# Graph attention and graph convolution on one core: the last head's output steps reordered, diagonal work taken out of the prologue, one cast moved to VectorE

### What is the reference?

```python
h = relu(layernorm(x))
a = maximum(adj, eye)
q, k, v = h @ Wq[i], h @ Wk[i], h @ Wv[i]              # for each head i
scores = q @ k.T / 8 + 0.01 * eye - 1e16 * (1 - a)
x = x + sum_i softmax(scores_i) @ v_i @ Wo[i]
h = relu(layernorm(x))
dis = (adj.sum(axis=1) + 1e-8) ** -0.5
x = x + (dis[:, None] * adj * dis[None, :]) @ h @ W1.T + b1
```

### What was edited?

The prologue no longer computes the diagonal of the mask tiles; adj's own diagonal is loaded by a DMA of 2048 single elements in the last head's step 19. The transposed masks alternate between two PSUM buffers. GpSimd's second pair of copies in head 0's packing waits for VectorE's copies. In the last head VectorE, not ScalarE, makes the high part of each row tile's probabilities. The last two row tiles are weighed two steps later; the heads kept in DRAM and x are loaded back at other steps; the first three splits are spread over steps 13 to 15, each into one of six places instead of four; the masks' restoring is spread over single steps and block 0 is restored in the loop; a group's normalisation is cut into two halves and a high part in three successive steps; three aggregation groups instead of four stand in the loop, at other steps, and those behind it have another order.

```diff
--- before.py
+++ after.py
@@ -107,7 +107,7 @@
 
         return [r for r in range(RT) if ROW_STEP[r] + stage == g]
 
-    LATER = {}
+    LATER = {RT - 2: 2, RT - 1: 2}
 
     def weigh_step(r):
 
@@ -134,16 +134,15 @@
 
     def splits_at(s):
 
-        if s == OUT_STEP - 1:
-            return range(OUT_AHEAD)
-        return [k for k in range(OUT_AHEAD, NT) if OUT_STEP + k - OUT_AHEAD == s]
+        return [k for k in range(NT) if OUT_STEP + k - OUT_AHEAD == s]
 
     def out_index(s):
 
         return s - OUT_STEP if OUT_STEP <= s < OUT_STEP + NT else None
 
-    RESTORE = {9: [(2, 0)], 10: [(2, 1)], 11: [(2, 2)], 12: [(2, 3)], 19: [(3, 0), (3, 1)], 20: [(3, 2), (3, 3)]}
-    RESTORE_DIAG = {18: 2, 22: 3}
+    RESTORE = {9: (2, 0), 10: (2, 1), 11: (2, 2), 12: (2, 3), 20: (3, 0), 23: (3, 1), 26: (3, 2), 27: (3, 3),
+               28: (0, 0), 29: (0, 1), 30: (0, 2), 31: (0, 3)}
+    RESTORE_DIAG = {24: 2, 27: 3}
 
     def pool_step(s):
         return s % 2 == 0
@@ -153,6 +152,7 @@
         return n // 2 + 1
 
     adj_rows = adj.rearrange("(t p) m -> t p m", p=P)
+    adj_ends = bass.AP(tensor=adj.tensor, offset=0, ap=[[N + 1, P], [(N + 1) * P, NT], [1, 1]])
     x_rows = x.rearrange("(t p) d -> p t d", p=P)
     out_rows = out.rearrange("(t p) d -> p t d", p=P)
     mask_dram = nc.dram_tensor("mask_rows", (NT, P, N), bf16, kind="Internal").ap()
@@ -182,7 +182,6 @@
         wv = sb("wv", [P, 2, KT, HK], fp16)
         work = sb("work", [P, 16 * 1024], fp32)
         head_out = sb("head_out", [P, NT, KD], fp32)
-        diag_junk = sb("diag_junk", [P, P], bf16)
         id32 = sb("id32", [P, P], fp32)
         id16 = sb("id16", [P, P], fp16)
         idb = sb("idb", [P, P], bf16)
@@ -293,7 +292,14 @@
             k = OUT_ORDER.index(t)
             return (kept_first if k < 8 else kept_last)[:, k % 8:k % 8 + tiles, OLD:HK]
         free_masks = masks[:, 4:6, :].rearrange("p t n -> p (t n)").bitcast(fp16)
-        def o_parts(k): return free_masks[:, 2 * HK * (k % OUT_BUFS):2 * HK * (k % OUT_BUFS + 1)]
+        first_parts = masks[:, 0, :].bitcast(fp16)
+
+        def o_parts(k):
+
+            if k < 2:
+                return first_parts[:, 2 * HK * k:2 * HK * (k + 1)]
+            return free_masks[:, 2 * HK * ((k - 2) % OUT_BUFS):2 * HK * ((k - 2) % OUT_BUFS + 1)]
+
         def ot_sb(t): return (split_hi if t % 2 == 0 else split_lo)[:, :]
 
         def g_f(g): return work[:, 1024 * (g % 2):1024 * (g % 2) + 1024]
@@ -323,6 +329,8 @@
         def wo_ps(k): return aux_ps[k % 2][:, 1, 0:D]
         w1_ps = aux_ps[1][:, 1, :]
 
+        def mask_ps(c, half): return (scores_ps if c % 2 == 0 else acc_ps)[:, half, :].bitcast(bf16)
+
         def group_ps(g):
 
             return (scores_flat, flat(aux_ps[0]), flat(aux_ps[1]), flat(acc_ps))[g]
@@ -343,13 +351,14 @@
 
         w_loaded = sem("w_loaded")
         late_loaded = sem("late_loaded")
+        diag_loaded = sem("diag_loaded")
         x_parts = [sem(f"x_parts{i}") for i in range(4)]
         rows_loaded = [sem(f"rows_loaded{i}") for i in range(NA)]
         mask_loaded = [sem(f"mask_loaded{i}") for i in range(STREAMS)]
         mask_stored = [sem(f"mask_stored{i}") for i in range(NM)]
         adj_turned = [sem(f"adj_turned{i}") for i in range(CB0)]
         head_stored = [sem(f"head_stored{i}") for i in range(NB)]
-        heads_again = [sem(f"heads_again{i}") for i in range(2)]
+        heads_again = [sem(f"heads_again{i}") for i in range(NB)]
         resident_stored = sem("resident_stored")
         x_again = [sem(f"x_again{b}") for b in range(NB)]
         out_stored = sem("out_stored")
@@ -490,7 +499,13 @@
                 b = OUT_ORDER[8 * part + n * TB] // TB
                 sp.wait_ge(head_stored[b], 16 * (H - 1))
                 sp.dma_start(dst[:, n * TB:(n + 1) * TB, 0:OLD], heads_dram[b].rearrange("p t h k -> p t (h k)"))\
-                    .then_inc(heads_again[part], 16)
+                    .then_inc(heads_again[2 * part + n], 16)
+
+            def x_back(n):
+
+                tiles = slice(GROUPS[n] * TB, (GROUPS[n] + 1) * TB)
+                sp.wait_ge(scores_ready, (H - 1) * ST)
+                sp.dma_start(x2[:, tiles, :], x_rows[:, tiles, :]).then_inc(x_again[GROUPS[n]], 16)
 
             def store_resident(i):
 
@@ -536,18 +551,22 @@
                         sp.dma_start(w1_in, W1.rearrange("(t p) d -> p t d", p=P)).then_inc(late_loaded, 16)
                         sp.dma_start(bias, b1.rearrange("(a d) -> a d", a=1).to_broadcast([P, D]))\
                             .then_inc(late_loaded, 16)
-                    if h == H - 1 and s in (12, 14, 16, 18):
-                        b = GROUPS[(s - 12) // 2]
-                        sp.wait_ge(scores_ready, (H - 1) * ST)
-                        sp.dma_start(x2[:, b * TB:(b + 1) * TB, :], x_rows[:, b * TB:(b + 1) * TB, :])\
-                            .then_inc(x_again[b], 16)
-                    if h == H - 1 and s in (7, 9):
-                        heads_back(kept_first, 0, (s - 7) // 2)
-                    if h == H - 1 and s == 15:
+                    if h == H - 1 and s in (1, 4):
+                        sp.wait_ge(aux_done, job("value", H - 1, 0) + 1)
+                        heads_back(kept_first, 0, s // 4)
+                    if h == H - 1 and s == 6:
+                        x_back(0)
+                    if h == H - 1 and s == 19:
+                        x_back(1)
                         sp.wait_ge(aux_done, ROWS_DONE)
                         sp.wait_ge(resident_stored, 16 * len(RESIDENT))
-                    if h == H - 1 and s in (15, 17):
-                        heads_back(kept_last, 1, (s - 15) // 2)
+                        sp.wait_ge(ot_filled, 2)
+                        heads_back(kept_last, 1, 0)
+                        x_back(2)
+                        heads_back(kept_last, 1, 1)
+                        x_back(3)
+                        sp.dma_start(adj_diag.rearrange("p (t o) -> p t o", o=1), adj_ends,
+                                     allow_slow_non_contiguous=True).then_inc(diag_loaded, 16)
 
             sp.wait_ge(row_weighed, RT)
             for t in range(NR):
@@ -590,6 +609,8 @@
 
                 cols = slice(i * HALF, (i + 1) * HALF)
                 pool.wait_ge(aux_done, job("proj", 0, i) + 1)
+                if i == 1:
+                    pool.wait_ge(packs_ready, 2)
                 g_.tensor_copy(qB(0)[0:64, cols], split_hi[0:64, :]).then_inc(packs_half, 1)
                 g_.tensor_copy(kB(0)[0:64, cols], split_lo[64:128, :]).then_inc(packs_half, 1)
 
@@ -608,15 +629,15 @@
                     n = h * ST + s
                     if h < H - 1 and s == 5:
                         pool.wait_ge(packs_ready, 2 * h + 4)
+                    for k in splits_at(s - 1) if h == H - 1 else ():
+                        pool.wait_ge(o_hi_ready, k + 1)
+                        g_.tensor_tensor(o_parts(k)[:, HK:2 * HK], kept(k), o_parts(k)[:, 0:HK],
+                                         ALU.subtract).then_inc(o_lo_pool, 1)
                     for r in rows_at(n, TO_LOW):
                         row_low(r)
                     if s < ST and pool_step(s):
                         pool.wait_ge(hi_done, n + 1)
                         g_.tensor_tensor(prob_lo(n), prob(s), prob_hi(n), ALU.subtract).then_inc(lo_pool, 1)
-                    for k in splits_at(s) if h == H - 1 else ():
-                        pool.wait_ge(o_hi_ready, k + 1)
-                        g_.tensor_tensor(o_parts(k)[:, HK:2 * HK], kept(k), o_parts(k)[:, 0:HK],
-                                         ALU.subtract).then_inc(o_lo_pool, 1)
 
             pool.wait_ge(late_loaded, 48)
             for n in range(NB):
@@ -648,7 +669,7 @@
 
                 act.wait_ge(maskT_filled, 2 * c + 1)
                 a.activation(mask_T[:, 0:MP, c * P:(c + 1) * P],
-                             scores_ps[:, 0, :].bitcast(bf16).rearrange("p (m q) -> p m q", q=P), ACT.Copy)\
+                             mask_ps(c, 0).rearrange("p (m q) -> p m q", q=P), ACT.Copy)\
                     .then_inc(maskT_act, 1)
 
             def row_probabilities(r):
@@ -701,16 +722,21 @@
                 act.wait_ge(var_ready, 4 + n)
                 a.activation(root[:, cols], ve[:, cols], ACT.Sqrt).then_inc(root_ready, 1)
 
-            def normalise(n):
-
-                act.wait_ge(rstd_ready, 3 + n)
-                if n >= 2:
-                    act.wait_ge(g_ready, n - 1)
-                for u in range(TB):
+            def normalise(n, half):
+
+                if half == 0:
+                    act.wait_ge(rstd_ready, 3 + n)
+                    if n >= 2:
+                        act.wait_ge(g_ready, n - 1)
+                for u in (2 * half, 2 * half + 1):
                     k = GROUPS[n] * TB + u
                     last = a.activation(g_f(n)[:, u * D:(u + 1) * D], x2[:, k, :], ACT.Relu,
                                         bias=shift[:, k:k + 1], scale=rstd[:, k:k + 1])
```

(79 more changed lines are left out.)

### Where does the old version spend its time?

The page is one execution under the profiler, slowest core; times in us unless marked ns, Lnnn a source line. Parts: engine busy times, 40 slices in busy tenths (PEclk is TensorE's granted clock), DMA queues, the critical chain, the costliest instruction groups (busy, mean ns, idle before and its releaser), DMA issues.

```text
span 815.5 us, 22579 instructions
## 1 busy us (share of the span) xinstructions
PE 729.8 (89%) x9486; PEld 468.0 (57%) x9572; DVE 640.5 (79%) x1212; ACT 593.0 (73%) x558; POOL 460.0 (56%) x233
## 2 busy tenths in 40 slices
PE   2557789999999999999999999999999987788998
PEld 1333357565655666576556566755565655655456
DVE  7797888888789888988888788889888868665602
ACT  5876688888877888788788878888888989245110
POOL 1110566767666766686666767676767788534100
PEclk9879999999999999999999999999999989899999
DMA  9997889999989999999999999999999999890002
GB/s 277 386 421 280 254 174 188 212 188 216 205 188 193 217 205 195 202 205 208 209 190 208 205 197 199 203 207 190 244 209 209 217 216 194 178 187 21 1 27 78
DMA packets 335557, 163.10 MB, mean 200 GB/s; under 512 B 308960, under 2 KB 318048, under 8 KB 333408
## 3 DMA queue, kind: packets, MB, share of 16 engines
q1 hardware_dynamic: 335456, 161.65, 90.6%
HBM read 70.65 MB, written 14.16 MB: 104 GB/s over the span
## 4 chain that ended last, share of the span: by engine, by line
PE 59%; DVE 20%; issue 6%; DMA 5%; ACT 3%; POOL 3%; SPq 3%; DVEq 0%; ACTq 0%; POOLq 0%
DVE work L914 6%; PE aux_ps L1191 5%; PE aux_ps L1172 5%; PE aux_ps L1205 5%; DMA work<-work 4%; PE scores_ps L1278 4%; PE scores_ps L1279 4%; PE aux_ps L1209 4%; PE aux_ps L1347 3%; DVE aux_ps L897 3%; PE acc_ps L1247 3%; PE acc_ps L1245 3%; PE acc_ps L1246 3%; POOL work L586 3%; PE scores_ps L1280 3%
## 5 line engine op out<-in xcount | busy, mean ns | idle before, releaser
L586 POOL TENSOR_TENSOR work<-work 128x1024 f16<-128x1024 f32 x128 | 272.8, 2150 | 47.9 <-DMA work<-work 39.1
L615 POOL TENSOR_TENSOR work<-work 128x1024 f16<-128x1024 f32 x64 | 148.6, 2322 | 142.0 <-ACT work L733 141.9
L729 ACT ACTIVATE work<-scores_ps 128x1024 f32<-128x1024 f32 x128 | 130.3, 1018 | 98.1 <-PE scores_ps L1280 88.6
L897 DVE CUSTOM_DVE_ANT_0 aux_ps<-aux_ps,masks 128x1024 f32<-128x1024 f32 x120 | 146.7, 1233 | 44.8 <-PE aux_ps L1191 44.5
L914 DVE CUSTOM_DVE_ANT_0 work<-aux_ps,masks 128x1024 f32<-128x1024 f32 x128 | 155.9, 1218 | 19.6 <-POOL work L586 10.6
L733 ACT ACTIVATE work<-work 128x1024 f16<-128x1024 f32 x128 | 135.3, 1057 | 11.6
L657 ACT ACTIVATE work<-work,row_shift 128x2048 f32<-128x2048 f32 x64 | 127.1, 1987 | 0.0
L1301 PE MATMUL acc_ps<-values,work 128*128 128x65 f16 x1024 | 120.5, 193 | 5.2 <-DVE work L1087 3.6
L666 ACT ACTIVATE work<-work 128x2048 f16<-128x2048 f32 x64 | 121.2, 1894 | 0.0
L1305 PE MATMUL acc_ps<-values,work 128*128 128x65 f16 x1024 | 120.9, 196 | 0.0
L1303 PE MATMUL acc_ps<-values,work 128*128 128x64 f16 x1024 | 120.2, 193 | 0.0
(11 more groups left out here) (167 smaller groups left out, 1384.8 us busy)
## 6 DMA issues: line engine op xcount, KB each, us to landing
masks<-mask_rows SPq DMA_DIRECT2D x83, 512.0 KB, 4.4
work<-in_adj_dram SPq DMA_DIRECT2D x16, 1024.0 KB, 9.4
mask_rows<-packs SPq DMA_DIRECT2D x8, 512.0 KB, 6.8
mask_rows<-masks SPq DMA_DIRECT2D x8, 512.0 KB, 6.6
packs<-split_lo SPq DMA_DIRECT2D x28, 128.0 KB, 2.6
heads_kept<-head_out SPq DMA_DIRECT2D x28, 128.0 KB, 4.3
work<-work SPq DMA_TRANSPOSE x192, 4.4
work<-in_x_dram SPq DMA_DIRECT2D x4, 512.0 KB, 5.4
```

What stands on the lines that cost most here:

```text
L586: g_.tensor_tensor(row_lo_sb[:, cols], row_prob(r)[:, cols], row_hi_sb(r)[:, cols], ALU.subtract).then_inc(row_lo, 1)
L615: g_.tensor_tensor(prob_lo(n), prob(s), prob_hi(n), ALU.subtract).then_inc(lo_pool, 1)
L729: a.activation(prob(s), scores_flat, ACT.Exp).then_inc(exp_done, 1)
L897: v.tensor_tensor_reduce(out=aux_flat(n), in0=aux_flat(n), in1=rows[:, half * HALF:(half + 1) * HALF], scale=1.0, scalar=-3e38, op0=ALU.ad ...
```

### How long did it take before?

| what | value |
|---|---|
| median of 3 runs | 820.81 us (812.98 to 822.93) |
| time of the profiled execution | 817.28 us |
| its span | 815.5 us |
| PE / PEld busy | 729.8 us (89%) / 468.0 us (57%) |
| DVE / ACT / POOL busy | 640.5 us (79%) / 593.0 us (73%) / 460.0 us (56%) |
| chain that ended last | PE 59%, DVE 20%, issue 6%, DMA 5%, ACT 3%, POOL 3%, SPq 3% |
| granted TensorE clock, mean | 0.971 of full speed |

### What did the forecast say?

TensorE was taken to bound the kernel through the heads, with no engine full in the changed stages. 820.8 - 5 (prologue) - 6 - 3 (output steps) + 2 (last head) = 809 us, expected between 798 and 821.

### What happened to the run time?

Change in run time: +0.93%.

The changed kernel takes 827.31 us (median of 4 runs, 824.48 to 828.45) beside 820.12 us for the kernel before: a ratio of 1.0093, 95% interval 1.0056 to 1.0129. It is slower by 0.9%, where 1.4% faster was forecast. A second sample on another chip gave 828.99 us beside 819.04 us, a ratio of 1.0156 (1.0103 to 1.0209). The ratios rest on all the runs of both kernels and differ a little from the quotients of the medians. The profiled execution took 826.7 us, its span 824.6 us.

The account below looks back on a forecast made before the run.

Parts of the forecast that it names:

- The first step that failed: Last head: ScalarE loses eight casts of 1.90 us, VectorE gains them at 1.7 to 5.6 us each; counted plus 2 us.
- The second step that failed: Output steps: minus 6 us from halved normalisations, minus 3 us from a closer start, nothing for the moved aggregation group.
- The closer start: Output steps: later weighing of the last two row tiles and earlier heads let them start closer; minus 3 us.
- The 6 us: Output steps: three normalisations in halves, high part later, let evictions pass between; 2 us each, minus 6 us.
- The moved group: One aggregation group moves behind the loop, where TensorE is the gapless chain; costs there what it frees before.
- The prologue: Start, to about 72 us: less VectorE mask work and a second transpose buffer; together minus 5 us.
- the 7 us on VectorE: Prologue: sixteen diagonal reductions with waits, about 0.45 us each; only 4 us counted, as ScalarE awaits adjacency rows until 48 us.
- the transposes' second buffer: Prologue: removes part of the last two round trips between TensorE and ScalarE; 1 us.
- The forecast of the other side: Bunched reloads and 2048 diagonal elements stall twice, about 7 us, casts 5 us each: ends at 830 us; slower given 0.07.

### Why was the prediction wrong?

**The main cause.** The kernel became 0.9% slower because VectorE, and not ScalarE, casts the high part of the row tiles in the last head. With these casts alone put back on ScalarE the changed kernel took 820.85 us beside 818.69 us for the kernel before (ratio 1.0033, interval 0.9997 to 1.0069) instead of 827.31 us (1.0093); on another chip it took 820.5 us with the casts on ScalarE and the old order of the groups behind the loop, and 828.99 us as changed. With the casts alone moved in the kernel before it took 825.67 us, 1.03% more (0.69 to 1.37%). By the medians the casts cost 6.5, 8.5 and 7.0 us in these three comparisons; the first is between two chips, and the second also holds the order of the groups. Everything else in the change together made no difference that can be measured, where 14 us (1.7%) less were forecast for it: the interval of 0.9997 to 1.0069 leaves no room for that. So two steps of the prediction failed, by about as much each: 9.3 and 9.7 us in the profiled executions.

**The first step that failed is the last head.** The prediction took 15 us off ScalarE, put 1.7 to 5.6 us a cast on VectorE and booked plus 2 us, in a stage where it called no engine full. The size of a cast was not the fault: it took 1.5 us in the mean, below that range. The fault was the booking. TensorE was busy 61.6 of the 64.2 us there; ScalarE did not bound the last head, so what it lost bought nothing. VectorE had 13.5 us of idle time, and its subtractions stand between every second exponential and TensorE's matmuls. After the change 3.7 us of that idle time were left, ScalarE waited 21.8 us for the subtractions in the last head instead of 1.8, and TensorE 9.2 us instead of 1.7. The last head took 75.5 us instead of 64.2 in the profiled execution (75.6 in the second sample); with the casts undone, 68.7 and 65.2. And VectorE and GpSimd hold each other up: beside a GpSimd operation a subtraction took 3.15 us instead of 1.22, and an operation on 128x16 elements 2.1 us instead of 0.17. Moving the cast behind the subtraction gave nothing back (829.3 us). With the casts narrowed from 2048 to 128 columns the kernel took 823.28 us (ratio 1.0083, 1.0045 to 1.0121), which lies between and decides nothing by itself; in its profiled execution the last head fell to 67.3 us.

**The second step that failed is the output steps.** Minus 9 was forecast there: 6 for evictions that pass between the halves of three normalisations, 3 for a closer start, and nothing for an aggregation group that moved behind the loop. From the last exponential of the last head to the end the kernel before took 131.6 us and the changed one 132.3 us, so plus 0.7 came for minus 9.

- The closer start came: 4.1 us instead of 7.5 from the last exponential to the first eviction.
- The 6 us did not. From the first to the last eviction it took 61.8 us instead of 62.0, though the moved group, 3.45 us of TensorE's time, was no longer among them. With the casts on ScalarE it took 56.4 us, or 2.1 us less than before beyond that group. So much was not there to be won: before, TensorE waited only 4.3 us in all for ScalarE's evictions. It waited 1.7 us for them afterwards, but 4.7 us for the low part that VectorE makes ahead of the groups, and 4.3 us once more for VectorE's subtraction. This last wait, of the casts' making, is gone with the casts on ScalarE.
- The moved group was not free. Behind the last eviction the changed kernel took 66.5 us instead of 62.1, of which 3.45 us are the group; TensorE also stood 2.4 us for the diagonal of block 0, a wait that the kernel before did not have. With the casts on ScalarE this end took 68.0 us, and with the old order of the groups as well 65.5 us. The loop that the group had left was bound by waits in its steps and not by TensorE's work; what its leaving freed there was not measured alone.

**The prologue came near its forecast.** Minus 5 was forecast; the first matmul of the heads came at 68.64 us instead of 72.72 (67.4 to 69.5 in six executions). The reduction of the diagonal and its waits are gone. The chain of waits then ran through the arrival of adjacency rows, for which ScalarE waited until 62.9 us and not only until 48 us as the prediction had it, so that the 7 us on VectorE and the transposes' second buffer gave 4 us together.

**The forecast of the other side named the wrong wait.** It gave 830 us by the reloading of heads and x, with two stalls of 7 us, and casts of 5 us. VectorE waited 2.06 us for the heads, ahead of 717.4 us, and not measurably for the 2048 diagonal elements; the casts took 1.5 us each. That 830 lies near the measured 827.31 us is luck. With the casts on ScalarE the last head was 4.5 us longer than before in one profiled execution, where GpSimd waited 12.1 us for row transposes instead of 7.1, the longest time behind a block of heads fetched earlier; in another execution with the same last head it was 1.0 us longer. That this fetch is the reason was not tested.

### What carries over to other kernels?

Before work moves from one engine to another, read for both of them who waits for whom in that stage: here ScalarE, 91% busy, gave nothing when relieved, as TensorE hardly waited for it, and VectorE, at 79%, cost at once when it was loaded, as its result feeds the next matmul. Look first whether TensorE itself is full there: at 96% it left 2.6 us to win in the last head. Book an operation moved to VectorE beside a busy GpSimd with the waits that it causes on both, not with its own duration. And count work taken out of a loop that is bound by waits as freed time only for as long as someone waited for it, while at the end, where one engine runs nearly without a gap, it counts in full.

### What did the runs show of the hardware that was not expected?

Two VectorE operations on 128x16 elements took 2.10 and 2.05 us beside GpSimd's subtractions; in the kernel before, where they stand at 650.4 to 650.7 us and GpSimd rests until 650.70 us, such operations took 0.17 us each. The added 1.9 us are as long as those of a subtraction on 128x1024 elements (3.15 us instead of 1.22): in these rows the wait does not go by the operation's size. The reverse was useful: in the prologue GpSimd's second pair of copies was made to wait, and two of VectorE's copies of 64x1024 fell from 1.16 us each to 0.42 us:

```profile
40.91 0.42 DVE L884 COPY packs<-split_hi 64x1024 f16<-64x1024 f16 x1
41.35 0.42 DVE L885 COPY packs<-split_hi 64x1024 f16<-64x1024 f16 x1
```
